# Opening of a one-core attention and expert layer: another order of constants, router products and first tile, and matmuls without a reader

## The edit

Before its first use TensorE runs seven 128x128 matmuls on the constant tile `average` into a bank that nothing reads, and three more behind the turn of x. The unit matrix has a semaphore of its own. POOL clears `rows[0]` and the padded value tiles after the small constants, and the low part of the first x moves from POOL to VectorE and reads the bank itself, so that the copy `xT` falls away there. Wq is loaded by ScalarE's queue, the other weights by SyncE's in the order Wk, router, Wo, Wv. TensorE does the first queries ahead of the router's mean, then the first keys, the turn of Wo, the turn of the keys, the product of Wo and the router weights, the first scores and the first values; the slots begin with -1. The split of Wo comes after the first values on ScalarE and after the first masked scores on VectorE, and TensorE waits for it in slot 1.

```diff
--- before.py
+++ after.py
@@ -241,6 +241,7 @@
     sc_done = [m.sem(f"sc_done{p}") for p in range(SPG)]
     c_step, c_done, z_done = m.sem("c_step"), m.sem("c_done"), m.sem("z_done")
     parity_done, tri_done = m.sem("parity_done"), m.sem("tri_done")
+    ident_done, average_done = m.sem("ident_done"), m.sem("average_done")
     whi_done, wlo_done = m.sem("whi_done"), m.sem("wlo_done")
     wr_mean_ps, wr_c_done, woT_ps, woT_done, wo_wr_ps, wo_done = (
         m.sem(n) for n in ("wr_mean_ps", "wr_c_done", "woT_ps", "woT_done", "wo_wr_ps", "wo_done"))
@@ -280,7 +281,8 @@
     ROOT_STEPS = 1 + 3 * ROOT_ROUNDS
     LN_STEPS = TPS + 7 + ROOT_STEPS + 1
     RT_STEPS = 22
-    POOL_CONSTS = 8
+    POOL_CONSTS = 7
+    WARM = (7, 3)
     LAST = SEQS - 1
     TILES = SEQS * TPS
 
@@ -329,10 +331,10 @@
     @block.sync
     def _(sp):
         sp.dma_start(xin[0][:, 0:2, :], x_rows[0][:, 0:2, :]).then_inc(x0_ld, 16)
-        for n, w in enumerate((Wq, Wk, Wv)):
-            sp.dma_start(w_raw[n][:, :, :], w.rearrange("(k p) n -> p k n", p=P)).then_inc(w_ld[n], 16)
+        sp.dma_start(w_raw[1][:, :, :], Wk.rearrange("(k p) n -> p k n", p=P)).then_inc(w_ld[1], 16)
         sp.dma_start(wr[:, :, :], w_router.rearrange("(k p) e -> p k e", p=P)).then_inc(wr_ld, 16)
         sp.dma_start(wo[:, :, 0:D], Wo.rearrange("(k p) n -> p k n", p=P)).then_inc(wo_ld, 16)
+        sp.dma_start(w_raw[2][:, :, :], Wv.rearrange("(k p) n -> p k n", p=P)).then_inc(w_ld[2], 16)
         sp.dma_start(xin[0][:, 2:TPS, :], x_rows[0][:, 2:TPS, :]).then_inc(xin_ld[0], 16)
         sp.dma_start(xin[1][:, :, :], x_rows[1]).then_inc(xin_ld[1], 16)
         for p in range(SPG):
@@ -453,12 +455,9 @@
         step.step(pool.memset(ident[:, :], 0.0))
         step.step(pool.memset(cmask[:, :], 1.0))
         step.step(pool.memset(hmask[:, :, :], 1.0))
-        step.step(pool.memset(rows[0][:, :, :], 0.0))
         step.wait()
         pool.affine_select(out=ident[:, :], in_=ident[:, :], compare_op=ALU.not_equal, fill=1.0, base=0,
-                           pattern=[[-1, P]], channel_multiplier=1).then_inc(c_done, 1)
-        pool.iota(rows[0][:, :, TOKEN], [[0, BLK_G]], TOKENS, 1, allow_small_or_imprecise_dtypes=True).then_inc(z_done, 1)
-
+                           pattern=[[-1, P]], channel_multiplier=1).then_inc(ident_done, 1)
         step.step(pool.affine_select(out=hmask[:, :, :], in_=hmask[:, :, :], compare_op=ALU.is_ge, fill=0.0, base=0,
                                      pattern=[[-HD, HPH], [0, HD]], channel_multiplier=1))
         pool.affine_select(out=cmask[:, :], in_=cmask[:, :], compare_op=ALU.is_ge, fill=0.0, base=0,
@@ -466,8 +465,6 @@
         step.wait()
         pool.affine_select(out=hmask[:, :, :], in_=hmask[:, :, :], compare_op=ALU.is_ge, fill=0.0, base=HD - 1,
                            pattern=[[HD, HPH], [0, HD]], channel_multiplier=-1).then_inc(c_done, 1)
-        for v in v_pad:
-            pool.memset(v[:, :, :, :], 0.0).then_inc(v_zero, 1)
         pool.iota(token[:, :], [[P, TPG]], -TPG * P, 1, allow_small_or_imprecise_dtypes=True).then_inc(c_done, 1)
         pool.iota(revidx[:, :], [[-1, E]], E, 0, allow_small_or_imprecise_dtypes=True).then_inc(c_done, 1)
 
@@ -475,6 +472,11 @@
                   allow_small_or_imprecise_dtypes=True).then_inc(c_done, 1)
         pool.memset(ones[:, :], 1.0).then_inc(c_done, 1)
         pool.memset(kv_none[:, :, :], 0.0).then_inc(c_done, 1)
+        step.step(pool.memset(rows[0][:, :, :], 0.0))
+        for v in v_pad:
+            pool.memset(v[:, :, :, :], 0.0).then_inc(v_zero, 1)
+        step.wait()
+        pool.iota(rows[0][:, :, TOKEN], [[0, BLK_G]], TOKENS, 1, allow_small_or_imprecise_dtypes=True).then_inc(z_done, 1)
         pool.memset(x1g[:, :, D:ROW], 0.0).then_inc(x1g_zero, 1)
         last_slot = pool.to_reg(SLOTS - 1)
         pool.wait_ge(c_done, POOL_CONSTS)
@@ -516,7 +518,6 @@
             pool.wait_ge(xhi, pair + 1)
             pool.tensor_tensor(xT_lo[i][:, :, :], xT[:, :, :], f32(xT_hi[i][:, :, :]), ALU.subtract).then_inc(xlo, 1)
 
-        x_lo(0, 0)
         x_lo(1, 1)
 
         def of_group(g):
@@ -640,26 +641,28 @@
             act.wait_ge(shift_done, g + 1)
             act.activation(probs[:, :, :], shifted[:, :, :], ACT.Exp).then_inc(exp_done, 1)
 
+        act.dma_start(w_raw[0][:, :, :], Wq.rearrange("(k p) n -> p k n", p=P)).then_inc(w_ld[0], 16)
         act.wait_ge(w_ld[0], 16)
         act.activation(wq_hi[:, :, :], w_raw[0][:, :, :], ACT.Copy).then_inc(whi_done, 1)
-        x_hi(0, 0)
+        act.wait_ge(xt_ps, 1)
+        act.activation(xT_hi[0][:, :, :].rearrange("p k t -> p (k t)"), bQ[:, :], ACT.Copy).then_inc(xhi, 1)
         act.wait_ge(w_ld[1], 16)
         act.activation(wk_hi[:, :, :], w_raw[1][:, :, :], ACT.Copy).then_inc(whi_done, 1)
         act.wait_ge(w_ld[2], 16)
         act.activation(wv_hi[:, :, 0:D], w_raw[2][:, :, :], ACT.Copy).then_inc(whi_done, 1)
+        act.wait_ge(parity_done, 1)
+        q_out(0, 0)
+        k_out(0, 0)
         act.wait_ge(wr_c_done, 1)
         act.activation(wv_hi[:, :, D:D + E], wr_c[:, :, :], ACT.Copy).then_inc(whi_done, 1)
-        act.wait_ge(parity_done, 2)
         act.wait_ge(woT_ps, 1)
-        act.activation(woT[:, :, :, :].rearrange("p a b c -> p (a b c)"), bS[0][:, 1, :], ACT.Copy).then_inc(woT_done, 1)
+        act.activation(woT[:, :, :, :].rearrange("p a b c -> p (a b c)"), bV[:, :], ACT.Copy).then_inc(woT_done, 1)
+        kt_out(0)
+        act.wait_ge(v_zero, RING)
+        v_out(0, 0, 0)
+        x_hi(1, 1)
         act.wait_ge(wo_done, 1)
         act.activation(wo_hi[:, :, :], wo[:, :, :], ACT.Copy).then_inc(wo_hi_done, 1)
-        act.wait_ge(v_zero, RING)
-        q_out(0, 0)
-        k_out(0, 0)
-        v_out(0, 0, 0)
-        kt_out(0)
-        x_hi(1, 1)
         k_out(1, 1)
         v_out(1, 0, 1)
         kt_out(1)
@@ -895,27 +898,41 @@
                                 start=False, stop=(i == n - 2), skip_group_check=True)
             ins.then_inc(cum_ps, 1)
 
-        pe.wait_ge(c_done, POOL_CONSTS)
+        def warm(count):
+            for _ in range(count):
+                pe.matmul(bS[1][:, 1, 0:P], average[:, :], average[:, :], start=True, stop=True)
+
+        pe.wait_ge(average_done, 1)
+        warm(WARM[0])
+        pe.wait_ge(ident_done, 1)
         turn_x(0)
+        warm(WARM[1])
+        pe.wait_ge(wlo_done, 1)
+        pe.wait_ge(xlo, 1)
+        queries(0)
         pe.wait_ge(wr_ld, 16)
-        pe.wait_ge(parity_done, 2)
         for k in range(KD):
-            ins = pe.matmul(bS[0][:, 0, 0:E], average[:, :], wr[:, k, :], start=(k == 0), stop=(k == KD - 1))
+            ins = pe.matmul(bY[:, 0:E], average[:, :], wr[:, k, :], start=(k == 0), stop=(k == KD - 1))
         ins.then_inc(wr_mean_ps, 1)
+        pe.wait_ge(wlo_done, 2)
+        new_keys(0)
         pe.wait_ge(wo_ld, 16)
         for k in range(KD):
             for h in range(KD):
-                ins = pe.transpose(bS[0][:, 1, (KD * k + h) * P:(KD * k + h + 1) * P], wo[:, h, k * P:(k + 1) * P],
+                ins = pe.transpose(bV[:, (KD * k + h) * P:(KD * k + h + 1) * P], wo[:, h, k * P:(k + 1) * P],
                                    ident[:, :])
         ins.then_inc(woT_ps, 1)
+        turn_keys(0)
         pe.wait_ge(woT_done, 1)
+        pe.wait_ge(wr_c_done, 1)
         for h in range(KD):
             for k in range(KD):
-                ins = pe.matmul(bS[1][:, 0, h * E:(h + 1) * E], woT[:, k, h, :], wr_c[:, k, :],
+                ins = pe.matmul(bY[:, h * E:(h + 1) * E], woT[:, k, h, :], wr_c[:, k, :],
                                 start=(k == 0), stop=(k == KD - 1))
         ins.then_inc(wo_wr_ps, 1)
-        pe.wait_ge(whi_done, 4)
+        scores(0)
         pe.wait_ge(wlo_done, 4)
+        new_values(0)
 
         def slot(n):
 
@@ -933,6 +950,8 @@
             if n + 2 < TILES:
                 turn_keys(n + 2)
                 pe.wait_ge(v_done, n + 3)
+            if n == 1:
+                pe.wait_ge(wo_lo_done, 1)
             if n > 0:
                 if n + 2 >= TILES:
                     pe.wait_ge(resid, n - 1)
@@ -940,6 +959,10 @@
             if n % TPG == TPS and n > TPG:
                 pe.wait_ge(kt_done, n + 3)
                 places(n // TPG - 1)
+            if n == 0:
+                pe.wait_ge(wo_done, 1)
+                pe.wait_ge(c_done, POOL_CONSTS)
+                pe.wait_ge(tri_done, 1)
             if n >= 0:
                 if n > 0:
                     pe.wait_ge(y_out, n)
@@ -950,12 +973,9 @@
                     past(n)
                 values(n)
             if n + 2 < TILES:
-                if n == -2:
-                    pe.wait_ge(wo_done, 1)
-                    pe.wait_ge(wo_lo_done, 1)
                 scores(n + 2)
 
-        for n in range(-2, TILES):
+        for n in range(-1, TILES):
             slot(n)
 
 
@@ -1022,27 +1042,27 @@
 
     @block.vector
     def _(dve):
```

(22 more changed lines are left out.)

## The computation

```python
Q = (X @ Wq).reshape(B, L, H, d); K = (X @ Wk).reshape(B, L, H, d); V = (X @ Wv).reshape(B, L, H, d)
W = jnp.cumsum(jnp.einsum('blhd,blhe->blhde', K, V), axis=1)
Y = jnp.einsum('blhd,blhde->blhe', Q, W).reshape(B, L, D)
x = _layernorm(X + Y @ Wo)
...
dispatch, combine = _routing(xg, w_router)          # softmax, top 2 of 8, capacity 128
h = jax.nn.gelu(jnp.einsum('gech,ehf->gecf', jnp.einsum('gth,gtec->gech', xg, dispatch), wi))
out = jnp.einsum('gech,gtec->gth', jnp.einsum('gecf,efh->gech', h, wo), combine)
return _layernorm(x + out)
```

## Baseline

| what | value |
|---|---|
| median of 3 runs | 910.0 us (909.97 to 912.02) |
| profiled execution, its own time | 912.49 us |
| its span | 910.7 us |
| PE busy (TensorE matmuls) | 805.9 us, 88% |
| DVE busy (VectorE) | 582.0 us, 64% |
| ACT busy (ScalarE) | 383.7 us, 42% |
| POOL busy (GpSimd) | 357.2 us, 39% |
| PE busy from 0 to 7 us, from 7 to 14 us, from 14 to 21 us | 0.78, 5.93, 6.33 us |
| mean of the router weights (L903, 4 matmuls) | 7.65 us plus 1.03 us |
| turn of Wo (L908, 4 matmuls) | 8.53 us plus 1.09 us |
| Wo times router weights (L914, 8 matmuls) | 10.37 us plus 1.88 us |
| high parts of x (L593) and of Wo (L656) on ACT | 0.60 and 0.64 us |
| three query copies on ACT (L601, L603) | 1.27 and 0.60 us |
| copy of the turned Wo on ACT (L654) | 9.72 us plus 0.60 us |
| low part of Wq on DVE (L1032) | 0.68 us |
| fill of `slots` (L346, 16 transfers) | issued from 8.49 us on, over 28.42 us |

### One profiled run, no edit

One profiled execution on the slowest core, in us unless ns is written; L12 is line 12 of the kernel. 1 busy time (PEld: TensorE's weight loads), 2 busy tenths in 40 slices (PEclk: granted clock), 3 DMA queues, 4 the chain that ended last, 5 costly groups with the idle time before them and its releaser, 6 DMA issues. The chain is left out here.

```text
span 910.7 us, 22788 instructions
## 1 busy us (share of the span) xinstructions
PE 805.9 (88%) x8976; PEld 698.5 (77%) x8976; DVE 582.0 (64%) x1399; ACT 383.7 (42%) x892; POOL 357.2 (39%) x367
## 2 busy tenths in 40 slices
PE   6999999999999999999858579999999999999920
PEld 5777777778787787777647479998999899999920
DVE  2467877778686786877747505654566555655945
ACT  4444545445454444445213314443444434433335
POOL 3453173452726437174470653332233223332220
PEclk9999999999999999999987979999999999999975
DMA  9912131232312323021150182364136414427289
GB/s 313 339 49 72 49 97 54 91 94 71 101 45 75 93 86 105 26 96 49 49 191 24 45 206 27 92 164 94 20 92 163 94 19 92 117 24 208 24 249 328
DMA packets 86334, 96.23 MB, mean 106 GB/s; under 512 B 7038, under 2 KB 82084, under 8 KB 86256
## 3 DMA queue, kind: packets, MB, share of 16 engines
q1 hardware_dynamic: 70896, 77.74, 26.6%
q0 software_dynamic: 15360, 17.35, 10.8%
HBM read 51.91 MB, written 52.04 MB: 114 GB/s over the span
## 5 line engine op out<-in xcount | busy, mean ns | idle before, releaser
L570 POOL DMA_INDIRECT sums<-y,to x64 | 111.1, 1736 | 238.5 <-ACT y L717 213.9
L1053 DVE TENSOR_TENSOR s_sb<-bS,cmask 128x1024 f32<-128x1024 f32 x128 | 150.4, 1216 | 9.3 <-PE bS L841 8.1
L497 POOL DMA_INDIRECT slots<-x1g,idx_g x128 | 126.3, 987 | 62.6 <-issue 36.9
L709 ACT ACTIVATE hid<-bS 128x512 f32<-128x512 f32 x128 | 76.2, 598 | 100.6 <-PE bS L778 94.0
L776 PE MATMUL bS<-inT_hi,w_lo 128*128 128x512 f32 x256 | 103.1, 403 | 6.8 <-ACT hid L709 6.7
L1235 DVE CAST hid_hi<-hid 128x512 fp32r<-128x512 f32 x128 | 57.0, 445 | 71.0 <-ACT hid L709 69.8
L777 PE MATMUL bS<-inT_lo,w_hi 128*128 128x512 f32 x256 | 101.9, 398 | 0.0
L778 PE MATMUL bS<-inT_hi,w_hi 128*128 128x512 f32 x256 | 101.8, 398 | 0.0
L1237 DVE TENSOR_TENSOR hid_lo<-hid,hid_hi 128x512 fp32r<-128x512 f32 x128 | 89.7, 701 | 4.4
L1217 DVE TENSOR_TENSOR w_lo<-w_raw,w_hi 128x512 fp32r<-128x512 f32 x52 | 34.6, 690 | 69.6 <-ACT w_hi L699 69.6
L1067 DVE TENSOR_TENSOR r<-bV,x_sb 128x264 f32<-128x264 f32 x64 | 27.7, 432 | 78.9 <-PE bV L778 78.8
(11 more groups left out here) (166 smaller groups left out, 2074.8 us busy)
## 6 DMA issues: line engine op xcount, KB each, us to landing
slots<-rows SPq DMA_DIRECT2D x16, 544.0 KB, 9.6
rows<-slots SPq DMA_DIRECT2D x16, 544.0 KB, 5.9
x_sb<-in_L_attn_X SPq DMA_DIRECT2D x16, 512.0 KB, 4.1
w_raw<-in_L_ffn_wi SPq DMA_DIRECT2D x8, 1024.0 KB, 7.5
w_raw<-in_L_ffn_wo SPq DMA_DIRECT2D x8, 1024.0 KB, 5.8
sums<-x1g SPq DMA_DIRECT2D x16, 512.0 KB, 3.4
xin<-in_L_attn_X SPq DMA_DIRECT2D x15, 512.0 KB, 5.5
x<-sums SPq DMA_DIRECT2D x5, 1024.0 KB, 6.9
```

Source lines behind the costliest of these rows:

```text
L497: pool.indirect_dma_start(slots, bass.IndirectOffsetOnAxis(ap=idx_g[:, j:j + 1], axis=0), x1g[:, half * TPS + t, :], None, bounds_check=la ...
L570: pool.indirect_dma_start(sums, bass.IndirectOffsetOnAxis(ap=to[k % 2][:, j:j + 1], axis=0), y[k % 2][:, j, :], None, compute_op=ALU.add). ...
L709: act.activation(hid[f % 2][:, :], bH[f % 2], ACT.Gelu_apprx_tanh).then_inc(gelu_done, 1)
L1053: dve.tensor_tensor(s_sb[r % 2][:, 2 * half:2 * half + 2, :, :, :].rearrange("p i h j q -> p (i h j) q"), bS[half][:, :, :].rearrange("p i ...
```

## A guess before measuring

TensorE was taken to bound the kernel, busy 805.9 of 910.7 us. The second tile's start, 19.8 less 15 to 17 us, gave 3 to 5 us, 4.2 likely, kept to the end: 905.8 us, range 903.5 to 908.6.

## Timing with the edit

Change in run time: -0.52%.

The changed kernel took 906.33 us (median of 6 runs, 904.12 to 907.57), beside 910.88 us before; the ratio is 0.9948 with a 95% interval of 0.9935 to 0.9961. In a second set of runs it took 904.68 us beside 911.57 us, a ratio of 0.9926 (0.991 to 0.9941). The profiled execution took 907.57 us with a span of 905.8 us.

The account below looks back on a forecast made before the run.

Parts of the forecast that it names:

- Start of the queries: Opening on TensorE: first queries at about 6.8 us in place of 12.10 us, 5.3 us sooner.
- The second tile's start: TensorE, end of the opening: the second tile starts near 15 to 17 us in place of 19.8 us.
- The mis-sized term: Split of Wo on ScalarE, 0.64 us, behind the first values: delays the second tile's keys; no separate loss subtracted.
- The sum: Opening: 19.8 less 15 to 17 us, about 3 to 5 us off the start, 4.2 us likely.
- The warming: First tile on TensorE: at pace from the keys on, 12 matmuls save about 1.3 us, within the start's gain.
- Kept to the end: Attention tiles to kernel end: the start's 4.2 us stays whole, since this stretch's loads and stores run ahead.
- The other side: Opening: weight loads delay x, POOL's expert split delays first state; nothing gained, 911 us; same 0.22, slower 0.03.

## Review

### Why the prediction was right, and where a step missed

**The larger part of the gain is the earlier first tile; the rest goes with the ten matmuls, but not through the tiles.** Queries started at 7.49 and 7.07 us in two profiles in place of 12.10 and 11.87, and the first residual (the add of x to the first tile's attention output, on VectorE) at 31.28 and 30.08 us in place of 33.97 and 33.34: 3.0 us sooner in the mean (30.68 against 33.66), of a measured 4.55 us in one set of runs and 6.9 us in the other. With the ten matmuls that nothing reads taken out, the first residual still came 2.9 us sooner than before (mean 30.80) and the time was 0.9972 and 0.9966 of the kernel before, a gain of 2.6 and 3.1 us, about as much as the tile came sooner. With only these matmuls put into the kernel before, no tile came sooner and the time was 0.9978, a gain of 2.0 us.

With the router products put back ahead of the queries, and all else kept, the kernel took 910.08 us, 0.9981 of before and so about 3.0 us more than the changed kernel (0.9948). With the constants back in their old order it took 907.92 us, 0.9965 of before, about 1.5 us more, in intervals that overlap. The order of the products is thus likely the larger part; its share can't be read exactly, since the profiled execution (912.43 us, first residual 35.64 us) also met a stretch at half clock from 10 to 23 us. A straight line through all eleven sets of times bears the two causes out: by this estimate from the table of runs, a first residual 1 us later costs 0.9 us of time, the ten matmuls take 2.4 us off, and every set lies within 1.0 us of it.

**Direction and range.** The forecast was faster by way of an earlier first tile, 905.8 us with a range of 903.5 to 908.6. Both medians, 906.33 and 904.68 us, lie in it, and the path that it named, from the opening through the attention tiles, is the one that the runs show for the larger part.

**Start of the queries.** Forecast was 6.8 us, from x and the unit matrix being there near 4.2 us. Measured were 7.49 and 7.07 us. In the first profile the turn of x waited for x's transfer until 4.91 us; in the second it began at 4.48 us, right behind the seven matmuls, which end at 4.49 us, and shows no wait for x. Without those matmuls it waited for x until 4.38 and 4.66 us. The second tile's start (TensorE's turn of x for the next pair of tiles) was forecast at 15 to 17 us, and came at 16.17 and 14.97 us. The Trainium skill, page "TensorE: Matmul & The Clock Gate", Part 1, has throttling as TensorE's default state, which activity releases; the trace agrees in the kernel before, whose queries ran at 0.226 us apart after a start from idleness and at 0.118 us later.

**The mis-sized term.** The sum took 3 to 5 us off the start, 4.2 likely, as the lead at the second tile's start, and kept all of it to the end. At that place it was nearly right: 3.62 us in the first pair of profiles (16.17 against 19.79) and 4.18 us in the second (14.97 against 19.15). But at the first residual the lead was 2.69 and 3.26 us, 3.0 in the mean. The term put at nothing is what the next steps took back, 0.9 us in both pairs. The turn of x took 1.05 us in place of 0.66, at a granted clock of 0.50. The copy of Wo's high part (0.65 us, 0.54 us of it in the way) stood ahead of the second tile's keys on ScalarE, as the forecast had said without subtracting it.

**The warming.** The forecast gave the ten matmuls about 1.3 us within that span. They brought the queries to 2.4 GHz, and at the first scores the 1.3 us was there: 13.30 and 12.48 us with them, 14.54 and 13.91 us without. At the first residual it was gone: 31.28 and 30.08 us (mean 30.68) with them, 31.11 and 30.48 us (mean 30.80) without. TensorE had then idled for ScalarE's copy of the keys, from 10.7 to 11.7 us in the first profile, and in both profiles the values behind the scores ran at 1.2 GHz, from about 14 to 17 us, while without the matmuls they ran at 2.4 GHz. Eight more such matmuls in that gap kept the clock at full and brought the residual to 29.69 us, with no gain in time that the runs can tell: 0.9935 of the kernel before (905.64 us), beside 0.9926 for the changed kernel in the same set.

**Kept to the end.** Through the attention the lead was kept to 0.05 us up to the last tile but one (2.69 us at the first residual, 2.74 near 455 us), so that step held; at the last tile it was 1.80 us in this pair of profiles and 2.96 us in the other. Behind it two things came that the forecast did not have. At the hand-over to the experts the granted clock falls to half for a time that differs between executions of the same kernel: 0.69 then 0.79 in two windows of one execution of the kernel before, 0.83 then 1.00 in another. From its last tile to its experts' first output these took 25.00 and 22.78 us, a difference of 2.2 us in one kernel. From the first residual to the experts' last output the two kernels differ by only 0.2 us in the mean of two profiles each. And the stretch behind the experts' last output was 38.0 and 38.2 us after, 39.3 and 38.8 us before: 1.0 us. Together 3.0, 0.2 and 1.0 us make the 4.2 us between the mean spans (909.0 and 904.8), so that the total agreed with the forecast as closely as it did was partly luck: the end gave what the start lacked.

**What stays open.** The length of the stretch at the end goes with the ten matmuls wherever they stand. With them taken out the kernel took 908.02 and 908.33 us, by the ratios 2.2 and 3.6 us more than the changed kernel, and the end lasted 39.1 and 40.2 us. With them alone in the kernel before, no tile came sooner, but the end lasted 37.98 us. With the ten moved behind the turn of Wo the first residual came 2.1 us later than without any, the end lasted 38.09 us and the time was the same, 908.36 us. Seven profiles with them (37.96 to 38.18 us) and four without (38.81 to 40.19 us) do not overlap. The traces show one thing that goes with it each time: SyncE's queue took 0.37 us to issue one load at the end (`x1g<-sums`) in the seven, and 1.40 to 3.04 us in the four, where the issue also began sooner against the last output copy. Why ten matmuls at the start should change that is not shown. Nor is the difference between the changed kernel's two ratios, 0.9948 and 0.9926.

**The other side.** The forecast's way to slower, x delayed by weight loads on two queues and POOL waiting for the expert weights, did not come. x was there by 4.91 and 4.48 us, and POOL began the split of the expert weights at 19.72 and 19.79 us, where it began at 22.86 us before. In the first profile that was right behind the low part of x; in the second POOL waited 1.21 us for the weights' transfer, but its first sum for the state still came at 25.78 us, 3.26 us sooner than at 29.04 us in the kernel before's second profile. What did come was another transfer: Wv, now loaded last of the four, held ScalarE up ahead of its query copies until 9.13 us in the first profile, and they began 2.17 us behind the first query, against 1.75 us in the second, where Wv was there by 7.46 us.

### What to carry to other kernels

Time taken from an opening is worth what is left of it at the first result of the steady loop, so follow the lead along the chain, past every copy that was moved in between, and subtract those. Matmuls without a reader, ahead of the first work, brought the matmuls close behind them to full clock (0.28 us each) but, put alone into the kernel before, not its queries, which came behind several waits at 12.70 us (0.41 us each), and where TensorE then waited for ScalarE the lead was gone at the first residual. Run such an addition both ways, taken out of the new kernel and put alone into the old one: here that showed a gain of about 2 us which no tile carried. Where spans of one kernel differ by 2.0 to 3.4 us, a change of 4 us needs the kernel repeated, and parts of it tell more by the time of a fixed row than by the total.

### What was not expected of the hardware

- In the kernel before, the windows show a granted clock of 1.00 from 0 to 14 us while its matmuls stood 0.226 us apart, the pace of 1.2 GHz; only the falls that come later are shown (0.50 from 14 to 17 us after). The pace of equal matmuls tells the clock there, not the column.
- The kernel before met a half clock at the hand-over from attention to experts of about 10 us in one execution (479 to 489 us) and under 4 us in another (480 to 483 us), each time behind a stretch in which TensorE was mostly idle (busy 1.89 and 2.11 us of the 5 from 475 to 480 us). The Trainium skill, "TensorE: Matmul & The Clock Gate", Part 1, says that the gate's check is free-running and does not restart with the kernel; the differing stretches agree with that, and do not prove it.
- Ten matmuls on TensorE that nothing reads went with an end of the kernel shorter by about 1.3 us (mean 38.07 us of seven profiles against 39.37 of four), over 850 us after them and on other engines, and with one DMA issue of SyncE's queue there of 0.37 us in place of 1.40 to 3.04 us.
